# An early-fusion transformer layer: attention output added to the tokens in PSUM, and softmax sums inverted in eighths

### What does this kernel compute?

```python
h = concat(patch_embedding(x) + pos, text_table[x_txt])        # (8, 1056, 192)
q, k, v = split(layernorm(h) @ W_attn + b_attn); q, k, v = q @ P_q, k @ P_k, v @ P_v
w = softmax(causal(q @ k.T / sqrt(8)))                         # 12 heads
h = h + ((w @ v) @ W_back) @ W_proj + b_proj
n = rmsnorm(layernorm(h), g1)
a = gelu(quantized(n) @ ternary(w1).T)                         # 768 wide
h = h + quantized(rmsnorm(a, g2)) @ ternary(w2).T
```

### What was edited?

From tile 6 on, the tokens are added to the projection in PSUM by a second product with an identity matrix, and ScalarE copies the sum back over the tokens; VectorE's addition of these tiles goes. The softmax sums of each batch are loaded as 96 rows of 144 (eight DMA issues), inverted by one VectorE instruction a batch, stored to HBM (eight issues) and loaded with the context of that batch; for batches 0 to 6 this happens during the attention of the next batch. The product that spreads them contracts over 12 rows in place of 84 or 96, and TensorE now waits for the context load ahead of it. The order of ScalarE's passes gets the three copies of a group.

```diff
@@ -146,6 +146,9 @@
 QW = QG * NTT
 SQ = QT * QW
 QROWS = 32 * (QT - 1) + VW
+EIGHTHS = 2 * QT
+EIGHTH = SQ // EIGHTHS
+SUMS_AT, INVERSE_AT, STORE_AT = 3, 5, 8
 
 
 QK_STORES = 2
@@ -171,12 +174,12 @@
 CGRP = 3
 CG = CT // CGRP
 IMAGES = B * NT
+BY_VECTOR = 2 * CGRP
 H_RING = 3
 LN_RMS = 1.0 + RMS_EPS
 LN_REST = LN_EPS * RMS_EPS
 FLOOR = (Q_EPS / 127.0) ** 2
 TAIL = HEADS - LEAD
-CONTEXT_READY = TAIL - TAIL % H
 
 
 def stores_of(b):
...
@@ -311,9 +315,10 @@
         mrows = sb("mrows", [3 * NTT, ROW_RING, P], BF16)
         av = sb("av", [P, RING3, QW])
         cx = region([RING2, SQ])[0:CR]
-        sums = sb("sums", [HEADS, QT, QW])
-        rsums = sb("rsums", [HEADS, SQ])
-        spread = sb("spread", [HEADS, B, CR])
+        sums = sb("sums", [EIGHTHS * H, EIGHTH])
+        rsums = sb("rsums", [EIGHTHS * H, EIGHTH])
+        inverse = sb("inverse", [H, RING2, SQ])
+        spread = sb("spread", [H, CR])
         cxn = sb("cxn", [CR + 1, RING2, SQ])
         hB = region([H_RING, NT, D])
 
...
@@ -475,7 +480,7 @@
             for k in range(RING2):
                 sp.dma_start(cxn[CR:CR + 1, k, 0:S], row_of_ones).then_inc(late_loaded, 16)
                 sp.dma_start(cxn[CR:CR + 1, k, S:SQ], row_of_ones[:, 0:SQ - S]).then_inc(late_loaded, 16)
-            sp.dma_start(spread[:], spread_rows.rearrange("b r c -> r b c")).then_inc(late_loaded, 16)
+            sp.dma_start(spread[:], spread_rows[0, 0:H]).then_inc(late_loaded, 16)
             sp.dma_start(w1f[:], w1).then_inc(late_loaded, 16)
             sp.dma_start(w2f[:], w2).then_inc(late_loaded, 16)
             sp.wait_ge(const_step, FILLED)
@@ -553,11 +558,23 @@
                                      mrows[3 * NT:3 * NTT, x].rearrange("p (m r q) -> p r m q", r=2, q=NTXT)[:, r]
                                      ).then_inc(text_in[u // TEAM % RING2], 16)
 
-            def load_sums(lo, hi, loaded):
-
-                sp.dma_start(sums[lo:hi], c_dram[lo:hi].rearrange("h (c r) t -> h r c t", c=QT)[:, HD]).then_inc(loaded, 16)
+            def load_sums(b):
+
+                for k in range(RING3):
+                    sp.wait_ge(av_stored[k], 16 * ((b + 1) * H // RING3))
+                for e in range(EIGHTHS):
+                    c, at = e // 2, e % 2 * EIGHTH
+                    sp.dma_start(sums[e * H:e * H + H], c_dram[b * H:b * H + H, 32 * c + HD, at:at + EIGHTH]
+                                 ).then_inc(sums_loaded, 16)
+
+            def store_inverse(b):
+                sp.wait_ge(rsums_ready, b + 1)
+                for e in range(EIGHTHS):
+                    sp.dma_start(r_dram[b, :, e * EIGHTH:e * EIGHTH + EIGHTH], rsums[e * H:e * H + H]).then_inc(rsums_stored, 16)
 
             def load_context(b):
+                sp.wait_ge(rsums_stored, 16 * EIGHTHS * (b + 1))
+                sp.dma_start(inverse[:, b % RING2], r_dram[b]).then_inc(cx_loaded[b % RING2], 16)
                 for c in range(QT):
                     sp.dma_start(cx[:, b % RING2, c * QW:c * QW + QW], c_dram[b * H:b * H + H, 32 * c:32 * c + VW]
                                  ).then_inc(cx_loaded[b % RING2], 16)
@@ -571,9 +588,6 @@
                 if 1 <= hh <= H_RING:
                     load_embedded(hh - 1)
                 if hh == H_RING + 1:
-                    for k in range(RING3):
-                        sp.wait_ge(av_stored[k], 16 * (CONTEXT_READY // RING3))
-                    load_sums(0, CONTEXT_READY, sums_loaded)
                     for b in range(RING2):
                         load_context(b)
 
@@ -620,17 +634,19 @@
                         load_rest(b + 1)
                 else:
                     first_loads_of_c(hh)
+                if b and hh == SUMS_AT:
+                    load_sums(b - 1)
+                if b and hh == STORE_AT:
+                    store_inverse(b - 1)
                 if seq + LEAD - 1 < HEADS:
                     rows_to_queries(seq + LEAD - 1)
             context_out(HEADS - 1)
 
-            for k in range(RING3):
-                sp.wait_ge(av_stored[k], 16 * (HEADS // RING3))
-
-
-            load_sums(CONTEXT_READY, HEADS, last_sums_loaded)
+            load_sums(B - 1)
 
             def stores_and_loads(i):
+                if i == 1:
+                    store_inverse(B - 1)
                 if is_group(i):
                     mine = range(i * CGRP, i * CGRP + CGRP)
                     sp.wait_ge(out_done, mine[-1] + 1)
@@ -889,10 +905,19 @@
                     act.wait_ge(up_done, g * CGRP)
                 nc.scalar.activation(x1T, x1TP, ACT.Copy, bias=-OFFSET).then_inc(x1T_copied, 1)
 
+            def attended(n):
+
+                if n < IMAGES:
+                    act.wait_ge(proj_done, n + 1)
+                    nc.scalar.copy(tokens(n), projP).then_inc(h2_ready, 1)
+
             def passes(i):
                 here, after, later = i * CGRP, (i + 1) * CGRP, (i + 2) * CGRP
                 if is_group(i + 1):
                     square(after + 1)
+                if is_group(i + 3, 2):
+                    attended((i + 3) * CGRP + 1)
+                if is_group(i + 1):
                     gelu(after + 2)
                 if is_group(i + 2, 1):
                     token_integers(i + 2)
@@ -900,10 +925,14 @@
                     hidden_across(here + 1)
                 if is_group(i + 1):
                     square(after + 2)
+                if is_group(i + 3, 2):
+                    attended((i + 3) * CGRP + 2)
                 if is_group(i + 2, 1):
                     tokens_across(i + 2)
                 if is_group(i):
                     hidden_across(here + 2)
+                if is_group(i + 4, 2):
+                    attended((i + 4) * CGRP)
                 if is_group(i + 2):
                     gelu(later)
                     square(later)
@@ -1046,6 +1075,12 @@
                 nc.vector.tensor_reduce(nmax[:, x, 0:NT], blocks[:, x].rearrange("p (t n) -> p t n", n=NT), AX_X, ALU.min
                                         ).then_inc(nm_ready, 1)
 
+            def inverse_sums(b):
+                dve.wait_ge(sums_loaded, 16 * EIGHTHS * (b + 1))
+                if b:
+                    dve.wait_ge(rsums_stored, 16 * EIGHTHS * b)
+                nc.vector.reciprocal(rsums[:], sums[:]).then_inc(rsums_ready, 1)
+
             for n, (u, (kind, which)) in enumerate(USES):
 
                 x, place = u % RING2, s1P[n % S1_RING]
@@ -1062,6 +1097,8 @@
                                             ).then_inc(s1_read, 1)
                     if which == 0 and u:
                         best_of_blocks(u - 1)
+                    if which == 0 and u >= H and u % H == INVERSE_AT + LEAD:
+                        inverse_sums(u // H - 1)
                 else:
                     at, many = (at_pair(which), GRP) if kind == FOUR else (at_pair(which) + GRP, NT - 1 - GRP)
                     nc.vector.tensor_reduce(blocks[:, x, at:at + many], by_block[:, 0:many], AX_X, ALU.max, negate=True
@@ -1083,16 +1120,13 @@
                     link(nc.vector.tensor_reduce(w2s[:], w2q[:].rearrange("p f d -> p d f"), AX_X, ALU.add))
                 assert count[0] == W2_STEPS
 
-            def inverse_sums(heads):
-                nc.vector.reciprocal(rsums[0:heads], sums[0:heads].rearrange("p c t -> p (c t)")).then_inc(rsums_ready, 1)
-
             def normalise(b, c):
 
                 k = b % RING2
                 in_order = cxn[0:CR, k].rearrange("p (t c q) -> p t c q", c=QT, q=QG)[:, :, c]
                 dve.wait_ge(spread_done, b * QT + c + 1)
                 if c == 0:
-                    dve.wait_ge(cx_loaded[k], 16 * QT * (b // RING2 + 1))
+                    dve.wait_ge(cx_loaded[k], 16 * (QT + 1) * (b // RING2 + 1))
                     if b >= RING2:
                         dve.wait_ge(proj_done, (b - RING2 + 1) * NT)
                         dve.wait_ge(text_done, b - RING2 + 1)
@@ -1192,23 +1226,19 @@
                 before, here, after = (i - 1) * CGRP, i * CGRP, (i + 1) * CGRP
                 next2, next3 = (i + 2) * CGRP, (i + 3) * CGRP
                 spread, texts = spread_in(i - 1), TEXT_IN.get(i - 1, ())
+                if i == 1:
+                    inverse_sums(B - 1)
                 if is_group(i):
                     peak_of_hidden(here + 1)
                 if is_group(i + 2, 1):
                     mean_and_variance(next2)
                 if spread:
                     b, c = spread
-                    if (b, c) == (B - 1, 0):
-                        dve.wait_ge(last_sums_loaded, 16)
-                        dve.wait_ge(spread_done, b * QT)
-                        inverse_sums(HEADS)
                     normalise(b, c)
                 if texts:
                     attended_text(texts[0])
                 if is_group(i + 2, 1):
                     statistics(next2 + 2)
-                if is_group(i + 3, 2):
-                    attended(next3)
                 if is_group(i - 1):
                     output(before)
```

(21 more changed lines are left out.)

### Where does the old version spend its time?

One profiled execution on the slowest core, in us unless ns is written; L12 is line 12 of the kernel. 1 busy time (PEld: TensorE's weight loads), 2 busy tenths in 40 slices (PEclk: granted clock), 3 DMA queues, 4 the chain that ended last, 5 costly groups with the idle time before them and its releaser, 6 DMA issues.

```text
span 1208.1 us, 39265 instructions
## 1 busy us (share of the span) xinstructions
PE 1089.0 (90%) x15183; PEld 735.7 (61%) x15183; DVE 981.8 (81%) x2266; ACT 800.4 (66%) x1595; POOL 282.8 (23%) x901
## 2 busy tenths in 40 slices
PE   6869999989999999999999999999988777775775
PEld 5658888865666666665665666656644555554554
DVE  2435555559999999999999999999975999999995
ACT  0312112122888888888888888888855878875884
POOL 6001000011122122222212212221210343442451
PEclk9979999986999999999999999999988899998998
DMA  9367777741422404224132141331400122220101
GB/s 283 82 159 198 208 219 211 226 127 29 87 58 47 95 24 76 67 45 84 37 76 70 34 91 42 65 78 43 130 15 13 46 70 66 73 63 20 56 31 30
DMA packets 84718, 104.94 MB, mean 87 GB/s; under 512 B 18200, under 2 KB 72633, under 8 KB 82587
## 3 DMA queue, kind: packets, MB, share of 16 engines
q1 hardware_dynamic: 84450, 102.39, 33.2%
q0 software_dynamic: 96, 0.20, 0.0%
HBM read 64.03 MB, written 37.81 MB: 84 GB/s over the span
## 4 chain that ended last, share of the span: by engine, by line
PE 60%; DVE 26%; issue 7%; DMA 2%; SPq 2%; ACT 1%; POOL 1%; DVEq 0%; ACTq 0%; POOLq 0%
PE psum L1488 19%; PE psum L1459 11%; PE psum L1294 9%; DVE blocks L1067 8%; PE psum L1326 4%; PE psum L1420 4%; PE psum L1465 3%; DVE shared L1160 3%; DVE shared L1181 2%; PE psum L1332 2%; PE psum L1397 2%; DVE blocks L1061 2%; DVE shared L1188 1%; DVE bnC L1124 1%; DVE rsums L1087 1%
## 5 line engine op out<-in xcount | busy, mean ns | idle before, releaser
L921 ACT ACTIVATE shared<-psum 128x512 f32<-128x512 f32 x960 | 503.7, 578 | 71.8 <-PE psum L1459 35.8
L1067 DVE TENSOR_REDUCE blocks<-psum 128x4 f32<-128x512 f32 (+1 forms) x768 | 426.2, 615 | 0.0
L1459 PE MATMUL psum<-qs,ks 51*128 51x512 bf16 (+7 forms) x1728 | 325.4, 279 | 0.1
L1488 PE MATMUL psum<-shared,vs 128*9 128x160 f32 (+8 forms) x6144 | 284.2, 295 | 0.0
L1420 PE MATMUL psum<-ks,qs 51*128 51x512 bf16 (+1 forms) x960 | 227.7, 321 | 2.7
L1465 PE MATMUL psum<-below,halves 64*128 64x64 bf16 (+3 forms) x1920 | 206.6, 195 | 0.0
L1459 PEld LDWEIGHTS psum<-qs,ks 51*128 51x128 bf16 x1728 | 134.4, 94 | 111.9 <-ACT shared L921 73.0
L1488 PEld LDWEIGHTS psum<-shared,vs 128*9 128x9 f32 x6144 | 131.0, 90 | 56.3 <-issue 26.1
L1465 PEld LDWEIGHTS psum<-below,halves 64*128 64x128 bf16 x1920 | 150.3, 94 | 24.5 <-issue 0.7
L1061 DVE TENSOR_REDUCE blocks<-psum 128x4 f32<-128x512 f32 x192 | 132.9, 692 | 38.4 <-PE psum L1403 38.3
L1294 PE MATMUL psum<-shared 128*128 128x192 f32 x768 | 136.5, 337 | 23.1 <-DMA shared<-in_xT 19.7
(11 more groups left out here) (156 smaller groups left out, 1685.5 us busy)
## 6 DMA issues: line engine op xcount, KB each, us to landing
shared<-in_xT SPq DMA_DIRECT2D x15, 1536.0 KB, 8.6
context<-av SPq DMA_DIRECT2D x96, 118.1 KB, 1.9
qs<-q_parts SPq DMA_DIRECT2D x96, 99.0 KB
ks<-k_parts SPq DMA_DIRECT2D x96, 99.0 KB
embedded<-shared SPq DMA_DIRECT2D x16, 384.0 KB, 9.2
shared<-embedded SPq DMA_DIRECT2D x8, 768.0 KB, 5.0
q_parts<-shared SPq DMA_DIRECT2D x16, 288.0 KB, 2.7
k_parts<-shared SPq DMA_DIRECT2D x16, 288.0 KB, 3.7
```

The source lines that it names most:

```text
L921: nc.scalar.activation(w32[:, n * BANK:n * BANK + CHUNK_W[n]], s2P[(seq * NS2 + n) % RING3][:, 0:CHUNK_W[n]], ACT.Exp).then_inc(exp_done, 1)
L1067: nc.vector.tensor_reduce(blocks[:, x, at:at + many], by_block[:, 0:many], AX_X, ALU.max, negate=True).then_inc(s1_read, 1)
L1459: last = mm(place[:, at:at + w], kk[:, keys], q[:, P * j + a:P * j + a + w], start=True, stop=True, skip_group_check=True)
L1488: last = mm(place, value, mine, start=j == (NT if c == 0 else NT - 1), stop=True, skip_group_check=True)
```

### What were the times without the change?

| what | value |
|---|---|
| median of 3 runs | 1213.82 us (1212.22 to 1216.53) |
| the profiled execution | 1209.95 us, its span 1208.1 us |
| TensorE (PE) busy | 1089.0 us, 90% |
| VectorE (DVE) busy | 981.8 us, 81% |
| ScalarE (ACT) busy | 800.4 us, 66% |
| GpSimd (POOL) busy | 282.8 us, 23% |

### What did the forecast say?

The prediction took VectorE as the limit of the last stage, with all three engines near 10.7 us a group after the change. Gains and costs summed as 12 + 6 + 5 - 2 - 3 = 18 us, giving 1196 us, range 1184 to 1208.

### Did it help?

Run time went up by 6.3%.

The changed kernel takes 1291.88 us (median of 4 runs, 1288.63 to 1295.71), against 1213.02 us for the kernel before: a ratio of 1.0632, interval 1.0592 to 1.0673. It is slower by 79 us. The profiled execution took 1295.71 us.

A forecast was written before the change was run, and what follows sets the result against it.

The forecast's parts named there:

- 0.5 us on top for handshakes: Last stage: three engines within 0.1 us of each other will not reach 10.7 us a group; estimate 11.1 to 11.2.
- its own terms for ScalarE: Last stage: a 192-column copy in place of VectorE's addition, at most 1.3 us a group on top of 9.6, near 10.7.
- The slower case it named: TensorE's waits for tokens and ScalarE's copy, plus longer DMA queue: 1 us a group, 1 to 2 a batch; about 1222 us.
- VectorE's 20.3 us: Last stage: token addition, 350 ns for each of 58 tiles, leaves the limiting VectorE; 1.05 us a group.
- the forecast's 12 us: Last stage: gain over some 19 groups, at an estimated 11.1 to 11.2 us a group against 11.8.
- The second fp32 product: Last stage, TensorE: two instructions of about 268 ns each, 1.6 us a group on top of 9.0, near 10.7.
- the long inversion in the last stage: Reciprocal at 1093 us on saturated VectorE: 7.3 us become short ones of about 0.95 us, so 6.3 us go.
- the one at the end of the attention: Reciprocal at 890 us holds TensorE up in the attention's tail: about 5 us of the 7.3 gained.
- 5 us of cost: Seven short reciprocals in the attention, perhaps 2 us; more DMA issues each batch and before the last stage, perhaps 3 us.

### Why was the prediction wrong?

**The main cause.** The forecast was 1196 us, 1184 to 1208; the kernel took 1291.88 us. From tile 6 on, the projection's single place in PSUM was emptied by a ScalarE copy that stood too late in ScalarE's fixed order. TensorE waited for that copy, and ScalarE's next gelu waited for the up-projection that stood behind TensorE's wait: 41.7 us of the one and 66.7 us of ScalarE's waits for TensorE in 200 us of the last stage. A group of three tiles went from 12.0 to 15.3 us. With nothing changed but the places of two of the three copies in ScalarE's order, the kernel took 1204.08 us in place of 1291.88, and the wait for the copies fell to 1.0 us in 200.

**The step that failed.** The forecast added up each engine's work per group of three tiles, found 10.6 to 10.7 us for all three and put 0.5 us on top for handshakes, 11.1 to 11.2 us. One of its sums does not come out: its own terms for ScalarE, 9.6 and at most 1.3 us, make at most 10.9 and not 10.7. The copy took 312 ns, where 443 had been the upper bound, and with the copies moved the engines were busy for 9.9 us (TensorE), 10.1 us (ScalarE) and 10.9 us (VectorE) a group, which took 11.3 us; so the sums of work were near. But 11.3 us is the period of another order; with the order of the change a group took 15.3 us. The forecast took the order from the diff without following which instruction stands behind each wait: square, copy, gelu on ScalarE against projection, up-projection on TensorE. The slower case it named had the right mechanism, the wait for the copy before each projection, at 1 us a group and 1222 us; measured were 3.2 us a group (41.7 us over 13 groups) on TensorE alone, and a slower kernel was given 7 in 100.

**VectorE's 20.3 us.** The forecast took this much addition off VectorE, the limit before (118.15 of 120 us busy), and counted 12 us of it as gain. With the order as changed VectorE was busy 141.09 of 200 us, and its relief was worth nothing. With the copies well placed the kernel was 1.0 point of the time before faster than with the addition on VectorE (ratios 0.992 and 1.002), about the forecast's 12 us.

**The second fp32 product.** The forecast gave TensorE 1.6 us a group for the product that adds the tokens, and held that it would fit in. It did. With the product kept and only the copy put on VectorE, the kernel took 1216.98 us, the same as before.

TensorE's busy time was 12.1 us a group (157.73 over 13 groups) against 9.9 us for the same work with the copies moved (176.48 of 200 us, 11.3 us a group), so at most 2.2 of the 4.0 us a group came in as slower products. Products put ahead of every third projection raised the clock to 0.88, and the median was 5 us lower, with overlapping intervals. How much of the loss the clock would carry alone stays open, as it came and went with the waits. The Trainium skill, "TensorE: Matmul & The Clock Gate", section "HAM oscillation — how this bites in real kernels", describes such a loop, a wait in each turn and products at the lower clock behind it. Behind the 2.16 us wait at 1116 us the six transposes took 1.49 us where they took 0.82 us ahead of it, at a mean clock of 0.53 (1119 to 1122 us). That agrees with the page, though the wait here is for another engine's copy and the page's is for a DMA load.

**The inverses.** The forecast was a gain of 6 us from the long inversion in the last stage, 5 us from the one at the end of the attention, and 5 us of cost. With the addition on VectorE and the inverses in eighths the kernel took 1218.02 us, ratio 1.002 (0.9996 to 1.0044), so the net gain of 6 us was not there. By one profiled execution of each kernel, the tail of the attention gained 9.4 us, more than the 5 forecast. The attention lost 18.1 us, 2.6 us a batch, where the forecast had 5 in all: of the terms for the inverses this one was mis-sized. Of the 18.1 us, 12.2 were more idle time of TensorE and 5.9 more busy time for the same products. The trace of the changed kernel shows how, here in the first of seven batches (timeline, then windows of 1 us with TensorE's busy time first behind the length and its granted clock third from the end; L1444 is the product of row scores, L1096 and L1104 are VectorE's maxima over them):

```profile
407.53 0.69 DVE L1096 TENSOR_REDUCE blocks<-psum 128x4 f32<-128x512 f32 x1 [0.93 <-PE psum L1427]
...
408.27 1.04 DVE L1082 RECIPROCAL rsums<-sums 96x144 f32<-96x144 f32 x1
...
409.91 0.50 PE L1444 MATMUL psum<-ks,qs 51*128 51x384 bf16 x1 [1.02 <-DVE blocks L1104]
```

```profile
406.00:407.00 1.00, 0.23 (x10) 0.26 (x12) 0.61 (x2) 0.51 (x2) 0.00 (x0) 1.00 0.53 70
...
409.00:410.00 1.00, 0.09 (x3) 0.10 (x4) 1.00 (x3) 0.00 (x0) 0.60 (x3) 0.60 0.44 58
410.00:411.00 1.00, 1.00 (x12) 0.42 (x16) 1.00 (x3) 0.51 (x1) 0.00 (x0) 0.50 0.06 3
...
415.00:416.00 1.00, 1.00 (x14) 0.40 (x6) 0.29 (x1) 0.10 (x1) 0.00 (x0) 0.50 0.56 139
416.00:417.00 1.00, 1.00 (x18) 0.53 (x19) 0.61 (x2) 0.65 (x2) 0.00 (x0) 0.99 0.54 80
```

The 1.04 us inversion keeps VectorE from emptying the banks of row scores, and TensorE waits 1.02 us. The profile lists these waits of TensorE in the attention of the changed kernel (298 to 935 us), and two more of 0.3 and 0.2 us (total us, times, longest):

```profile
PE psum L1483 <- issue: 6.4, 3, 2.9
PE psum L1444 <- DVE blocks L1104: 6.4, 7, 1.0
PE psum L1483 <- ACT shared L950: 1.7, 2, 0.9
```

The wait behind the inversion came seven times, 6.4 us in all. The other two lines cost more, 8.1 us in five gaps in five of the seven batches: TensorE stands ahead of a head's score products (L1483). The first is that of 0.80 us at 406 us, the longest one of 2.9 us at 488 us. For three of the five gaps the profile names no releaser (issue), for two ScalarE's exponential. In each of the five batches the gap begins 2.1 to 4.3 us behind the eight loads of sums, which held SyncE's queue for 3.1 to 4.1 us ahead of the next row maxima; that this delay caused the gaps is read from the order of the queue and was not tested alone. After the two gaps at 406 and 409 us the clock stood at 0.5 for some 6 us. Windows of 10 us show such a stretch in three of the seven batches.

The last stage also begins later: the eight loads of the last batch's sums and five loads of inverse and context now stand between the last stored context and the first use. From the chain of waits of the kernel with the addition on VectorE (L567 is the load of sums, L579 that of the context, L1536 the product that spreads the inverses):

```profile
943.82 1.85 DMA context<-av
945.75 0.29 SPq L567
...
951.05 0.76 SPq L579
951.85 3.32 DMA shared<-context
...
955.21 1.29 PE psum L1536 x2
```

That is 9.5 us from the stored context to the next spreading product, of which TensorE waited 6.4 us for the load. VectorE's multiplication with the inverse sums began 10.9 us behind the stored context (956.53 us), where it began 6.4 us behind it before the change (943.18 us). So of the 6.3 us forecast from the shorter inversion in that stage not all could be left: the time behind the last exponential fell by 3.5 us.

### What carries over to other kernels?

When work moves to another in-order engine, sums of busy time say how fast the stage could be, not how fast this order is. For each wait on a single buffer, write down what stands behind it on both sides; if the copy that frees it stands behind work that needs the other engine's next product, the two wait in turn, and a few lines of order are worth more than the moved operation itself (88 us against some 12, the step from ratio 1.002 with the addition on VectorE to 0.992 with the copies well placed). A short instruction on an engine that is 94% busy still costs where a bound engine is fed through few buffers: TensorE waited behind each of the seven inversions of 1.04 us, 6.4 us in all. And small transfers need a look at what stands behind them in their queue: TensorE had as much idle time again shortly behind the eight loads, and with the lower clock the attention lost 2.6 us a batch.

### What was not expected of the hardware?

The two short gaps of TensorE at 406 and 409 us, of 0.80 and 1.02 us, were followed by some 6 us at half clock. Inverting 144 columns took 1.04 us and 1152 columns 7.3 us, which gives, as an estimate from these two sizes, 6.2 ns a column and 0.14 us fixed. The first stage was 4.7 us longer in the profiled run after (to the first row maximum 287.8 us, 283.1 before). In the six experiments, whose first stage has the same code as the changed kernel, it took 281.7 to 286.5 us; so this is put down to the run and left out of the reasons. It also says how far a difference of a few us between two single executions can be trusted.
